# GNN attention by powers of two: fp16 edge weights and tables, maxima subtracted from PSUM by VectorE

### Which function is being tuned?

```python
h = h_dir * h_mag                                  # (N, 256)
scores = h[src] @ a_s + h[tgt] @ a_t
mx = jnp.maximum(jax.ops.segment_max(scores, tgt, num_segments=N), -1000000000.0)
ex = jnp.exp(scores - mx[tgt])
se = jax.ops.segment_sum(ex, tgt, num_segments=N)
attn_weights = ex / (se[tgt] + 1e-10)
agg = jax.ops.segment_sum(h_src * attn_weights[:, None], tgt, num_segments=N)
h_combined = h + agg
...
# first layer's linear attention: k and v normed per head, then
dots = jnp.einsum('bhnd,bhne->bhde', k, v)
```

### What does the change do?

In stage B each row of h is also scaled by a factor exp(s - n ln 2), where n is the score s in units of ln 2, rounded; the scaled row is stored as a high and a low fp16 part beside n, in a second table `htab16` of the same row length (1032 bytes). In C this table is gathered. The edge weight is then a power of two: the one-hot, the product with n, and the maxima are fp16, laid out with the 18 chunks innermost. VectorE subtracts the row of maxima straight from PSUM, one ScalarE exponential per tile makes the 2250 columns of weights in fp16, and the mask pass is gone. TensorE takes two fp16 products per chunk (high and low) in place of one fp32 product. In stage A the buffers of keys and values are doubled, and `dots` of the pair before moves behind both `keys_values` of a pair.

```diff
-        kc = wide[:, 3840:4864].rearrange("p (u d) -> p u d", u=2)
-        vc = wide[:, 4864:5888].rearrange("p (u d) -> p u d", u=2)
+        spare = hot_flat[0:T, 0:4096].bitcast(F32)
+        kc = [wide[:, 3840:4864].rearrange("p (u d) -> p u d", u=2), spare[:, 0:1024].rearrange("p (u d) -> p u d", u=2)]
+        vc = [wide[:, 4864:5888].rearrange("p (u d) -> p u d", u=2), spare[:, 1024:2048].rearrange("p (u d) -> p u d", u=2)]
...
-                    wait(act, a_dots, t - 1)
-                    act.copy(kc[:, u, :], ps[2 * u][0:T, :]).then_inc(a_k, 1)
+                    wait(act, a_dots, t - 3)
+                    act.copy(kc[i % 2][:, u, :], ps[2 * u][0:T, :]).then_inc(a_k, 1)
...
                     sum_squares(k, 0)
+                    sum_squares(k, 1)
+                    deviations(k)
                     for p in turn_at.get(k, ()):
                         copy_turned(p)
-                    sum_squares(k, 1)
-                    deviations(k)
                     for g, first, last in stats_at.get(k, ()):
...
                     keys_values(k, 0)
-                    if k:
-                        dots(k - 1)
                     keys_values(k, 1)
                     for p in turn_at.get(k, ()):
                         turn(p)
+                    if k:
+                        dots(k - 1)
...
+                def store_rows(p):
+                    wait(sp, made, 1)
+                    wait(sp, b_low, p + 1)
+                    sp.dma_start(pair_rows(htab16, p), h16[:, :, :]).then_inc(b_h16s, 16)
...
+                def value_exp(p):
+                    wait(act, b_pow, 5 * p + 5)
+                    act.activation(smp[:, 10, :], smp[:, 9, :], ACT.Exp).then_inc(b_ve, 1)
+
+                def rows_high(p):
+                    wait(act, b_hv, 4 * p + 4)
+                    wait(act, b_h16s, 16 * p)
+                    act.copy(h16[:, :, 0:ROW16], hv).then_inc(b_hi, 1)
...
+                    scores = hrow[:, :, D + 1]
+                    wait(dve, b_h, 3 * p + 2)
+                    dve.tensor_scalar(smp[:, 8, :], scores, 1.0 / LN2, ROUND, ALU.mult, ALU.add).then_inc(b_pow, 1)
+                    wait(dve, b_pow, 5 * p + 1)
+                    dve.tensor_scalar(smp[:, 8, :], smp[:, 8, :], ROUND, None, ALU.subtract).then_inc(b_pow, 1)
+                    wait(dve, b_pow, 5 * p + 2)
+                    wait(dve, b_h16s, 16 * p)
+                    dve.tensor_copy(h16[:, :, 2 * ROW16], smp[:, 8, :]).then_inc(b_pow, 1)
+                    dve.scalar_tensor_tensor(smp[:, 9, :], smp[:, 8, :], -LN2_HIGH, scores, ALU.mult, ALU.add)\
+                        .then_inc(b_pow, 1)
+                    wait(dve, b_pow, 5 * p + 4)
+                    dve.scalar_tensor_tensor(smp[:, 9, :], smp[:, 8, :], -LN2_LOW, smp[:, 9, :], ALU.mult, ALU.add)\
+                        .then_inc(b_pow, 1)
+
+                def scaled_rows(p):
+                    wait(dve, b_ve, p + 1)
+                    dve.tensor_scalar(hv[:, :, D], smp[:, 10, :], VALUE_SCALE, None, ALU.mult).then_inc(b_hv, 1)
+                    dve.scalar_tensor_tensor(smp[:, 11, :], smp[:, 10, :], VALUE_SCALE, smp[:, 3, :], ALU.mult, ALU.mult)\
+                        .then_inc(b_hv, 1)
+                    wait(dve, b_hv, 4 * p + 2)
+                    wait(dve, b_h, 3 * p + 3)
+                    for u in range(2):
+                        dve.tensor_scalar(tmpp[:, u, :], tmpp[:, u, :], smp[:, 11, u:u + 1], None, ALU.mult)\
+                            .then_inc(b_hv, 1)
+
+                def rows_low(p):
+                    wait(dve, b_hi, p + 1)
+                    dve.tensor_tensor(h16[:, :, ROW16:2 * ROW16], hv, h16[:, :, 0:ROW16], ALU.subtract).then_inc(b_low, 1)
...
-                        ring[:, u, c, :], None, htab,
+                        ring16[:, u, c, 0:2 * ROW1], None, htab16,
...
-                    wait(pe, c_E, CH * t)
+                    wait(pe, c_P, t)
...
-                    wait(pe, c_P, t + 1)
+                    wait(pe, c_E, t + 1)
                     wait(pe, c_hc, t - 1)
                     for c in range(CH):
-                        last = pe.matmul(ps[u][0:T, 0:D + 1], big[:, u, c, :], ring[:, u, c, 0:D + 1],
-                                         start=(c == 0), stop=(c == CH - 1))
+                        pe.matmul(ps[u][0:T, 0:ROW16], edge_p[:, u, c, :], ring16[:, u, c, 0:ROW16],
+                                  start=(c == 0), stop=False)
+                        last = pe.matmul(ps[u][0:T, 0:ROW16], edge_p[:, u, c, :], ring16[:, u, c, ROW16:2 * ROW16],
+                                         start=False, stop=(c == CH - 1))
                     last.then_inc(c_agg, 1)
...
-                    wait(act, c_row, t + 1)
-                    wait(act, c_vm, t + 1)
-                    for c in range(CH):
-                        act.activation(big[:, u, c, :], ps[3][:, P:P + T], ACT.Exp,
-                                       bias=ring[:, u, c, D + 1:D + 2]).then_inc(c_E, 1)
+                    wait(act, c_P, t + 1)
+                    wait(act, c_agg, t - 1)
+                    act.activation(edge_p[:, u, :, :].rearrange("p c d -> p d c"), edge[:, u, :, :], ACT.Exp,
+                                   bias=bits[:, 0:1], scale=LN2).then_inc(c_E, 1)
...
                     for e in range(3):
                         gelu(j, e)
+                    gelu(j, 3)
                     if ahead:
                         edge_exp(j + 2, 0)
                     if front:
                         tanh(j + 1)
-                    for e in range(3, 6):
+                    for e in range(4, 6):
...
-                    wait(dve, c_P, t - 1)
-                    dve.tensor_tensor(hot[:, u, :, :], col(relw[:, bass.ds(t * CH, CH)], T),
-                                      mid(iota[:, :], CH), ALU.is_equal).then_inc(c_hot, 1)
+                    wait(dve, c_E, t - 1)
+                    dve.tensor_tensor(edge[:, u, :, :], edge_iota, mid(relw[:, bass.ds(t * CH, CH)], T),
+                                      ALU.is_equal).then_inc(c_hot, 1)
                 def maxima(i, u):
                     t = i * 2 + u
                     wait(dve, c_rows[u], 16 * CH * (i + 1))
-                    dve.tensor_scalar(hk[:, u, :], ring[:, u, :, D + 1], hbound[:, 0:1], None, ALU.add)\
+                    dve.tensor_scalar(hk16[:, u, :], ring16[:, u, :, 2 * ROW16], nshift[:, 0:1], None, ALU.add)\
                         .then_inc(c_hk, 1)
                     wait(dve, c_hk, t + 1)
                     wait(dve, c_hot, t + 1)
-                    wait(dve, c_agg, t - 1)
-                    dve.tensor_tensor(big[:, u, :, :], hot[:, u, :, :], col(hk[:, u, :], T), ALU.mult)\
+                    dve.tensor_tensor(edge[:, u, :, :], edge[:, u, :, :], mid(hk16[:, u, :], T), ALU.mult)\
                         .then_inc(c_V, 1)
                     wait(dve, c_V, t + 1)
                     wait(dve, c_vT, t - 1)
-                    dve.tensor_reduce(vm[:, u, :], big[:, u, :, :].rearrange("p c d -> p d c"), AX, ALU.max)\
-                        .then_inc(c_vm, 1)
+                    dve.tensor_reduce(vm[:, u, :], edge[:, u, :, :], AX, ALU.max).then_inc(c_vm, 1)
                 def shift(i, u):
                     t = i * 2 + u
-                    step = steps(c_chain, 4 * t)
-                    ht = ht_all[:, bass.ds(t, 1)]
+                    step = steps(c_chain, 2 * t)
                     m, s = sm[:, 0, u:u + 1], sm[:, 1, u:u + 1]
                     wait(dve, c_vT, t + 1)
                     step(dve.tensor_reduce(m, ps[3][0:T, 0:P], AX, ALU.max))
-                    step(dve.tensor_scalar(s, m, nbound[0:T, 0:1], ht, ALU.add, ALU.add))
-                    step(dve.tensor_scalar(s, s, -1e9, ht, ALU.max, ALU.subtract))
-
-                    step(dve.scalar_tensor_tensor(s, m, 0.0, s, ALU.is_gt, ALU.mult))
+                    step(dve.tensor_scalar(s, m, EDGE_FLOOR, low_all[:, bass.ds(t, 1)], ALU.max, ALU.max))
                     wait(dve, c_row, t - 1)
-                    dve.tensor_scalar(dg[:, u, :], ident[0:T, 0:T], s, -1.0, ALU.mult, ALU.mult).then_inc(c_dg, 1)
+                    dve.tensor_scalar(dg[:, u, :], ident[0:T, 0:T], s, None, ALU.mult).then_inc(c_dg, 1)
                 def edge_weights(i, u):
                     t = i * 2 + u
-                    wait(dve, c_E, CH * (t + 1))
-                    dve.scalar_tensor_tensor(big[:, u, :, :], big[:, u, :, :], FAR, hot[:, u, :, :],
-                                             ALU.min, ALU.mult).then_inc(c_P, 1)
+                    wait(dve, c_row, t + 1)
+                    dve.tensor_tensor(edge[:, u, :, :], edge[:, u, :, :], col(ps[3][:, P:P + T], CH), ALU.subtract)\
+                        .then_inc(c_P, 1)
```

More of the change, by code:

```diff
@@ L48 @@
 FAR = 9.0
+LN2 = 0.6931471805599453
+LN2_HIGH = 0.693359375
+LN2_LOW = -2.12194440e-4
+ROUND = 12582912.0
+SCORE_LIMIT = 600.0
+EDGE_FLOOR = 60.0
+VALUE_SCALE = 1024.0
+EDGE_BITS = 14
+ROW16 = D + 1
```

(101 more changed lines are left out.)

### What does the profiler show before the change?

The page is one execution under the profiler, slowest core; times in us unless marked ns, Lnnn a source line. Parts: engine busy times, 40 slices in busy tenths (PEclk is TensorE's granted clock), DMA queues, the critical chain, the costliest instruction groups (busy, mean ns, idle before and its releaser), DMA issues. The chain is left out here.

```text
span 3709.3 us, 50808 instructions
## 1 busy us (share of the span) xinstructions
PE 3231.3 (87%) x14540; PEld 2633.0 (71%) x14540; DVE 2369.0 (64%) x5951; ACT 1273.4 (34%) x3021; POOL 2112.9 (57%) x2088
## 2 busy tenths in 40 slices
PE   4888599999999999999996658888888888888888
PEld 2444378888888888888886547677777776767777
DVE  5656555656565656565633467787777877778774
ACT  2453133333333333333332123334343433333332
POOL 1224375656565656565611376777777767676760
PEclk7989799999999999999997579999999998989999
DMA  4334333333333333333312133333333333333330
GB/s 140 95 82 162 108 108 101 111 100 111 100 111 99 112 99 112 100 111 100 112 39 91 46 100 84 90 97 93 96 94 94 97 89 92 91 89 95 91 91 9
DMA packets 221171, 356.30 MB, mean 96 GB/s; under 512 B 48496, under 2 KB 163130, under 8 KB 221111
## 3 DMA queue, kind: packets, MB, share of 16 engines
q0 software_dynamic: 86400, 236.97, 23.1%
q1 hardware_dynamic: 132201, 116.06, 10.6%
q10 hardware_dynamic: 2510, 2.56, 0.2%
HBM read 304.20 MB, written 51.25 MB: 96 GB/s over the span
## 5 line engine op out<-in xcount | busy, mean ns | idle before, releaser
L1609 POOL DMA_INDIRECT ring<-htab,idx x900 | 1011.8, 1124 | 268.1 <-issue 267.8
L397 POOL DMA_INDIRECT ring<-xtab,idx x900 | 944.8, 1050 | 272.8 <-issue 272.1
L1313 ACT ACTIVATE h<-ps,bn 128x250 f32<-128x250 f32 x800 | 401.0, 555 | 931.1 <-PE ps L1118 746.3
L1939 PE MATMUL ps<-ring,kT_all 128*125 128x257 f32 x1800 | 435.9, 404 | 48.0 <-DVE kT_all L2174 48.0
L1939 PEld LDWEIGHTS ps<-ring,kT_all 128*125 128x125 f32 x1800 | 358.8, 201 | 120.3 <-DVE kT_all L2174 58.2
L2088 ACT ACTIVATE h<-ps,cols 128x250 f32<-128x250 f32 x400 | 160.6, 467 | 788.3 <-PE ps L1983 787.7
L2002 PE MATMUL ps<-W,h 128*125 128x256 f32 x1600 | 412.3, 407 | 6.5 <-ACT h L2088 6.5
L1983 PE MATMUL ps<-uT,W 128*128 128x250 f32 x1600 | 403.7, 401 | 0.0
L1118 PE MATMUL ps<-h,W 128*128 128x250 f32 x1600 | 372.6, 375 | 18.6 <-ACT h L1313 18.6
L1246 PE MATMUL ps<-Wo,h 128*125 128x256 f32 x1600 | 380.4, 381 | 3.7 <-ACT h L1313 1.2
L1118 PE MATMUL ps<-uT,W 128*128 128x250 f32 x1600 | 379.1, 379 | 1.8 <-ACT h L1313 1.8
(11 more groups left out here) (324 smaller groups left out, 4182.2 us busy)
## 6 DMA issues: line engine op xcount, KB each, us to landing
ring<-xtab,idx POOLq DMA_INDIRECT x900
ring<-htab,idx POOLq DMA_INDIRECT x900, 2.8
htab<-hrow SPq DMA_DIRECT2D x25, 252.0 KB
xtab<-Wo SPq DMA_DIRECT2D x25, 250.0 KB
nslow_d<-zeros SPq DMA_DIRECT2D x25, 250.0 KB
base<-nslow_d SPq DMA_DIRECT2D x25, 250.0 KB
xin<-in_x SPq DMA_DIRECT2D x25, 250.0 KB
xT<-xnT_d SPq DMA_DIRECT2D x25, 250.0 KB, 3.2
```

The source lines that it names most:

```text
L397: pool.indirect_dma_start(ring16[:, u, c, 0:2 * D], None, xtab, bass.IndirectOffsetOnAxis(ap=idx[:, u, c:c + 1], axis=0)).then_inc(b_rows[ ...
L1313: act.activation(target[:, m, :], ps[bank][:, m * D:m * D + TP], ACT.Relu, bias=bn[:, layer, 1, 2 * e + m:2 * e + m + 1], scale=bn[:, laye ...
L1609: pool.indirect_dma_start(ring[:, u, c, :], None, htab, bass.IndirectOffsetOnAxis(ap=idx[:, u, c:c + 1], axis=0)).then_inc(c_rows[u], 16)
L1939: last = pe.matmul(ps[u][0:T, 0:D + 1], big[:, u, c, :], ring[:, u, c, 0:D + 1], start=(c == 0), stop=(c == CH - 1))
```

### How long did it take before?

| | before |
|---|---|
| median of 3 runs | 3697.87 us |
| profiled execution: its time, its span | 3711.07 us, 3709.3 us |
| busy share of the span: PE, DVE, ACT, POOL | 87%, 64%, 34%, 57% |
| stage B, 500 to 1800 us: PE, DVE, ACT, POOL busy | 1279.39, 761.41, 444.83, 819.34 of 1300 us |
| stage C, 2000 to 3600 us: PE, DVE, ACT, POOL busy | 1312.13, 1182.70, 563.38, 1080.66 of 1600 us |
| granted TensorE clock, B and C | 1.00, 0.87 |

### What was predicted before the run?

Stage C was taken as bound by a loop through GpSimd's gather ring, with TensorE waiting for the reduce. From 3698 us, minus 180 (C), minus 28 (A), plus 8 (B) gave 3498, predicted as 3500 us, range 3430 to 3585.

### Faster or slower?

New time over old: 1.0376, so slower.

The changed kernel takes 3839.55 us, the median of four runs (3837.56 to 3847.37), against 3700.76 us before in the same comparison: a ratio of 1.0376, 95% interval 1.0345 to 1.0408. It is slower by 139 us, where 3500 us was forecast. The profiled execution has a span of 3845.5 us.

A forecast was written before the change was run, and what follows sets the result against it.

The forecast's parts named there:

- a loop through GpSimd's gather: Stage C: gather after a half's sums, then multiply and reduce, TensorE waiting; 62.5 us a pair, to shorten by 7.2 us.
- mostly off the loop: Stage C: the 18 exponentials and the mask pass were taken as mostly outside the gather loop, with no gain counted.
- The sums in fp16: Stage C, TensorE: a tile's sums fall from 8.6 us to about 4.2 us, 4.4 us less.
- The maximum's reduce: Stage C: with chunks innermost, the strided reduce falls from 4.34 us to the multiply's 2.50 us, 1.8 us less.
- The fp16 multiply and one-hot: Stage C: the fp16 one-hot and multiply were given nothing in the sum.
- GpSimd was given about 1 us a pair: Stage C: GpSimd's issues suffer somewhat less from VectorE, perhaps 1 us.
- Stage A was forecast to give 28 us: Stage A: doubled buffers and later dots remove over half of TensorE's 41.2 us wait for scaled values, about 28 us in all.
- Stage B was given 8 us of loss: Stage B: TensorE is full, VectorE and ScalarE have room for some 4 us more a pair; 8 us added.
- other side: Stage C gains nothing: PSUM subtraction and single exponential hold TensorE's sums 4 us a tile; about 3800 us; slower given 0.02.
- Its other half: Stage B: the added per-node passes delay TensorE by 5 us a pair, part of the about 3800 us case.
- 55.3: Stage C: forecast time of a pair in us after 7.2 us less, not far above GpSimd's own floor of 54.1 us.

### Why was the prediction wrong?

**The main cause.** The kernel became slower because ScalarE's new exponential writes its 2250 fp16 weights transposed, with a stride, and so takes 10.05 us, where the 18 small exponentials before took 4.70 us together. With its read and write both contiguous (TensorE then loads its weights with the stride) this exponential took 2.17 us and the kernel 3512.01 us, 5.1% faster than before in place of 3.8% slower. With nothing changed but the side that carries the stride, the read in place of the write, it took 4.31 us and the kernel 3591.48 us: 248 us hang on the order in which one instruction writes. The rest of the 328 us to 3512.01 comes with the layout that needs no stride on ScalarE at all.

**The step that failed.** The forecast found that stage C is closed by a loop through GpSimd's gather, listed what gets shorter on that loop, and set the exponentials aside in one sentence, as "mostly off the loop". That was true of the 4.70 us before: TensorE waited only 23.6 us in 19 pairs for the mask behind them. It was not asked of what replaces them, which had no duration in the sum at all: the diff turned the output by `rearrange`, and the single exponential was taken to be short. It also moved to another place: before, VectorE only masked behind it; now VectorE's subtraction comes first and TensorE's sums directly after it.

Both exponentials of a pair then lie on one new loop. The first tile's holds back the tanh that VectorE waits for (195.5 us in 17 pairs, 11.5 us each); then come the norm, the router and the second tile's subtraction; then the second tile's exponential, and behind that a small copy that TensorE waits for (232.5 us in 18 waits, 12.9 us each). VectorE waits for TensorE's products behind that copy (195.9 us in 18) before it turns to the next pair, and so the loop closes. When the exponential got 5.74 us shorter (strided read), a pair got 9.8 us shorter, of 11.5 possible; when it got 7.88 us shorter (contiguous), 13.0 of 15.8. The change also moved the first tile's exponential behind the fourth expert's GELU in ScalarE's order. No run tests this move alone; it stands in every kernel with a short exponential too, and these are faster than before.

**Why an engine that is busy 40% of the time binds.** ScalarE's share rose only from 34% to 40%, while VectorE's, GpSimd's and TensorE's fell. The share tells nothing here; the waits do. TensorE's waits for ScalarE rose to 22.4 us a pair, its work fell by 6.4 us, and the period rose from 62.5 to 68.6 us. The waiting costs a second time: after 12.87 us of idleness the sums ran 5.2 us at a granted clock of 0.50, the 1.2 GHz level, before they got 1.00, so that tile's sums took 6.75 us in place of 36 x 0.111 = 4.0.

**The terms of the sum.**
- The sums in fp16 were forecast at 4.2 us a tile at full clock (36 products of 257 columns at 225 ns for 512 are 4.07). The time per product, 0.111 us, gives 4.0: right, but hidden behind the new wait.
- The maximum's reduce with the chunks innermost, at 4.34 us before, was forecast at 2.50 us and took 2.498; its input also went from fp32 to fp16, and no run separates the two. The fp16 multiply and one-hot, for which nothing was counted, fell from 2.5 to 1.33 us as well.
- GpSimd was given about 1 us a pair, for less hindrance by VectorE. It got 36 x (1129 - 972) ns = 5.7 us in issues and 2 x (1371 - 198) ns = 2.3 us in its index copies. That VectorE's shorter passes are the reason is read from the timeline and was not tested alone: in the kernel before, an issue of 2.83 us stood at 2701.69, just where VectorE ran a two-operand pass from SBUF for 2.50 us from 2701.21.
- The subtraction from PSUM was not priced; it takes 2.49 us, 1.17 us more than from SBUF. With an SBUF operand in its place (and the maxima left out) the kernel took 3766.43 us, still above before.
- Stage A was forecast to give 28 us and gave 49: besides the wait of 41.2 us that fell to 4.4, the granted clock from 100 to 350 us rose from 0.90 to 0.94.
- Stage B was given 8 us of loss and had none.

The "other side" of the forecast named the single exponential behind the subtraction as what could hold the sums by 4 us a tile, near 3800 us, and gave it and all like it 2 in 100. The way was the right one, though the exponential delays a small copy and a tanh more than the sums themselves; it deserved a price from the diff and not a small chance. Its other half, a delay of TensorE in stage B, did not happen.

That the kernel with contiguous weights lands at 3512 us, and its pair at 55.6 us where 55.3 was forecast, is in good part luck and does not vindicate the sum. Two of its terms are off there, in opposite directions: the sums save next to nothing, since the strided weight loads make them 8.4 us a tile, and GpSimd saves 8.3 us a pair where 1 was counted. Nor is the loop the one of the forecast alone: TensorE's longest wait there is still the one for ScalarE's small copy (91.0 us in 18 pairs, 5.1 us each). Which loop closes the period in that kernel was not tested.

**With the Trainium skill.** The Trainium skill's page "SBUF — State Buffer", section "Door 1: The DMA port swizzle", says that SBUF is accessed in lines of 16 bytes, and that consecutive accesses that each go to a new line pay a penalty. The trace agrees in kind: at 36 and 250 bytes, both beyond a line, the time is nearly the same. That passage has no price, and no word on reads against writes: here a strided read made the pass 2.0 times as long, a strided write 4.6 times. The Trainium skill's page "ScalarE: Activation LUTs", section "What ACT_TABLE_LOAD costs", puts an ACTIVATE whose bias is a tensor operand, as here, at about 280 ns plus 0.833 ns a column, which is an estimate of 2.15 us for 2250 columns. The contiguous pass took 2.17 us; the strided ones are not covered.

### What carries over to other kernels?

When a change merges many small instructions into one with a rearranged access pattern, price the new instruction by itself, and look at which side is strided: where ScalarE has to turn an fp16 tile, as here, let the read carry the stride and not the write (4.31 against 10.05 us), and if the consumer can take the other layout, keep both contiguous, but price what the stride costs the consumer. Then follow the new instruction's queue: what stands right behind it on its engine, however small, waits for all of it. An engine with a low busy share can lie on the loop that sets the period, and the waits, by releaser, show it where the shares do not.

### What did the runs show of the hardware?

- ScalarE's strided write of fp16 costs 4.4 to 4.5 ns a column (9.91 to 10.05 us for 2250), a strided read 1.9 to 2.0 ns, contiguous 0.96 ns, all overheads included. The durations hardly vary (10.03 to 10.08 us over 50 passes) whatever the other engines do meanwhile, and they follow the access pattern; nothing points to contention.
- TensorE's fp16 weight loads of 128x125 at a stride of 36 bytes took 330 ns, against a mean of 190 in the changed kernel with contiguous weights, where part ran at half clock. With the stride a product came every 0.233 us, whether the granted clock was 0.50 or 1.00, so in that range the clock does not set it, and the strided loads are the only thing changed on TensorE; with contiguous weights every 0.215 us at 0.50 and 0.111 us at 1.00.
- VectorE's subtraction with one operand in PSUM (2.49 us at 2705.95) did not hold GpSimd up, whose issues in that time kept their 0.94 to 0.95 us. In the kernel before, a pass of 2.50 us with both operands in SBUF coincides with a long issue (2.83 us). The page "SBUF — State Buffer" of the Trainium skill, section "SBUF: two separate sides", says that a VectorE instruction with two SBUF inputs can lock GpSimd out of a port that they share, for its whole length; these rows agree.

```profile
2705.70 0.95 POOL L1699 DMA_INDIRECT ring<-htab,idx  x1 [0.30 <-issue]
2706.96 0.94 POOL L1699 DMA_INDIRECT ring<-htab,idx  x1 [0.30 <-issue]
2708.20 0.95 POOL L1699 DMA_INDIRECT ring<-htab,idx  x1 [0.30 <-issue]
```

These are GpSimd's issues in the changed kernel during that subtraction. The pair of the kernel before, VectorE's pass and GpSimd's issue:

```profile
2701.21 2.50 DVE L2137 TENSOR_TENSOR hot<-relw,iota 128x2250 f16<-128x2250 f32 x1
2701.69 2.83 POOL L1609 DMA_INDIRECT ring<-htab,idx  x1 [0.30 <-issue]
```
